# A Mamba mixer and a ternary FFN on one core: the offsets that order the steps on each engine are set anew

### Which function is being tuned?

```python
def mixer(u, W_in, conv_w, conv_b, dt_bias, A_log, Dp, norm_w, W_out):   # u: 4 x 1024 x 512 f32
    zxbcdt = u @ W_in.T                        # z 1024, x|B|C 1280, dt 16 channels
    xBC = silu(causal_conv4(xBC) + conv_b)
    dt = softplus(dt + dt_bias); A = -exp(A_log)
    # in chunks: y_diag from exp(cumsum differences), states carried from chunk to chunk,
    # y_off from the state before the chunk
    y = y_diag + y_off + Dp * x
    yg = y * silu(z); yg = yg * rsqrt(mean(yg * yg) + 1e-5)
    return (yg * norm_w) @ W_out.T

def ternary(w):
    scale = mean(|w|) + 1e-8
    return clip(round(w / scale), -1, 1) * scale

def ffn(x, W_up, W_gate, W_down):              # 512 -> 2048 -> 512
    return (silu(x @ ternary(W_up).T) * (x @ ternary(W_gate).T)) @ ternary(W_down).T

x = layernorm(u + mixer(u, ...))
out = layernorm(x + ffn(x, ...))
```

### What was edited?

Nothing is computed differently. About 200 offsets of `LAG` and `LAG0` get new values, are added or are dropped, and the counts of `keep_warm` change: six matmuls ahead of each turn (`tr`) of the first tile, none ahead of `new_state` instead of four, eleven instead of nine ahead of `y_chunk`. The core of the diff, with the offsets that move most and those of PE:

```diff
         LAG = {
             ...
             "PE": dict(
-                cb=1.0, cs=-11.8, dec=-8.0, decay=-1.8, down=1.5, dt_first=-4.0, new_state=0.4, tr=-2.1, u_scale=-1.5, ...
+                cb=1.4, cs=-13.1, dec=-9.0, decay=-0.9, down=1.9, dt_first=-4.3, new_state=-0.7, tr=-2.5, u_scale=-1.1, ...
             ...
             "ALL": dict(
-                cb=4.5, decay=-1.1, down=0.7, res=1.6, scale_z=-11.7, u_scale=-0.1, ffn_store=3.5, ...
+                cb=4.3, decay=-1.4, down=-0.3, res=-3.9, scale_z=-15.0, u_scale=0.8, ffn_store=0.1, ...
             "DVE": dict(
-                dec=5.8, dt_first=0.2, new_state=0.8, project=4.9, tr=0.9, turn_y=2.0, u_scale=3.1, xdt=-1.7, ...
+                dec=8.2, dt_first=-0.3, new_state=0.4, project=2.1, tr=6.3, turn_y=1.6, xdt=-1.6, ...
         LAG0 = {
             "ALL": dict(
+                ffw0_abs_1=-35.8, ffw0_round_6=-2.6, ffw2_round_5=-11.3, conv_4=0.8, cb_3=1.0, gate_2=1.8, ...
-                silu_1=0.2, silu_2=-17.3, silu_4=1.6, x1_norm_3=0.3, xp_9=-9.5, res=14.0, project_2=2.8, ...
+                silu_1=2.9, silu_4=2.6, silu_5=-1.3, x1_norm_3=-5.0, xp_9=-10.4, res=16.8, project_2=1.5, ...
             "DVE": dict(
-                ffw0_abs=-17.2, ffw0_abs_3=9.4, ffw1_abs=1.5, ffw2_round_7=-3.8, inx_7=-17.0, tr=-9.6, ...
+                ffw0_abs=-1.3, ffw0_abs_3=-8.8, ffw1_abs=-22.0, ffw2_round_7=-20.0, inx_7=-21.4, tr=1.0, ...
             "ACT": dict(
-                ffw1_abs_4=11.8, ffw1_round_7=-1.1, outw_2=-16.8, outw_7=-8.0, ...
+                ffw1_abs_4=-1.3, ffw1_round_7=-35.7, inx_11=25.4, outw_2=-24.9, outw_7=-21.6, ...
             ...
-        WARM = {'wsum': 0, 'tr': 0, 'y_state': 0, 'new_state': 4, 'y_chunk': 9, 'turn_y': 9, 'turn_x1': 11}
+        WARM = {'wsum': 0, 'tr': 6, 'y_state': 0, 'new_state': 0, 'y_chunk': 11, 'turn_y': 24, 'turn_x1': 1}
```

More of the change, by code:

```diff
@@ L403, in build @@
         LAG = {
[L404 to L415, removed]
@@ L416, in build @@
-            "POOL": dict(ffn_last=-1.1, new_state=-2.9, project=3.7, rms=-3.7, xs=-9.5),
-            "SP": dict(cs_split=-1.1, ffn_store=-4.2, load_uT=-0.2, res=-7.7, tr=-3.3, turn_x1=-8.3,
-                turn_y=-0.3),
+            "ALL": dict(cb=4.3, cs_split=-2.3, dec=-8.3, decay=-1.4, down=-0.3, dt_first=-0.6, ffn_last=1.1,
+                ffn_store=0.1, gate=1.7, load_uT=28.2, new_state=-3.7, res=-3.9, rms=-1.0, scale_z=-15.0,
+                silu=-0.3, skip=-1.8, tr=4.3, turn_x1=0.5, u_scale=0.8, u_split=1.2, xdt=-0.6, xp=-0.2,
+                xs=-1.3),
@@ new lines, in build @@
+            "PE": dict(cb=1.4, cs=-13.1, dec=-9.0, decay=-0.9, down=1.9, dt_first=-4.3, ffn_last=-1.4,
+                gate=-1.3, new_state=-0.7, project=-0.7, tr=-2.5, turn_x1=1.8, turn_y=0.3, u_scale=-1.1,
+                up=-1.7, y_chunk=-4.1, y_state=-3.2),
+            "DVE": dict(cb=0.4, cs=6.1, cs_split=6.8, dec=8.2, decay=-0.5, down=0.5, dt_first=-0.3,
+                dt_second=6.4, ffn_last=0.7, gate=-0.5, new_state=0.4, project=2.1, scale_z=-8.1, silu=1.2,
+                tr=6.3, turn_y=1.6, u_split=-0.8, up=2.7, xdt=-1.6, y_chunk=-3.2, y_state=-1.6),
@@ L419, in build @@
+            "ACT": dict(conv=1.9, cs=1.9, cs_split=2.5, dec=-6.8, decay=-0.4, dt_first=0.5, ffn_store=4.6,
+                gate=1.0, rms=-1.5, rms_scale=6.7, turn_x1=-0.3, turn_y=4.4, up=1.3, x1_norm=0.1, xp=3.3),
+            "POOL": dict(ffn_last=-1.2, new_state=-2.9, project=3.7, rms=-3.7, xs=-9.6),
+            "SP": dict(cs_split=-4.1, ffn_store=-3.7, load_uT=18.9, res=-15.9, tr=-26.8, turn_x1=-11.9,
+                turn_y=-9.1),
         }
         LAG0 = {
[L421 to L455, removed]
+            "ALL": dict(cb=0.7, cb_1=-0.3, cb_3=1.0, conv_0=1.9, conv_1=0.9, conv_4=0.8, conv_5=0.4,
+                conv_6=-2.4, conv_8=-0.1, cs=0.8, decay_0=-0.8, decay_1=0.1, decay_2=2.2, dt_first=2.4,
+                dt_second=0.3, ffn_store=-1.6, ffw0_abs_1=-35.8, ffw0_abs_4=0.7, ffw0_round_6=-2.6,
+                ffw1_abs=1.2, ffw1_abs_0=-0.4, ffw1_abs_1=7.9, ffw1_abs_2=-0.4, ffw1_abs_3=0.5, ffw1_round=0.3,
+                ffw1_round_5=-0.3, ffw1_round_6=-12.2, ffw2_abs_0=-1.1, ffw2_abs_2=-5.4, ffw2_abs_3=0.6,
+                ffw2_round=-0.3, ffw2_round_5=-11.3, gate=2.6, gate_1=-0.4, gate_2=1.8, gate_3=0.4, inx=-0.1,
+                inx_0=-0.5, inx_1=-0.8, inx_10=-14.2, inx_11=-1.2, inx_2=0.1, inx_6=0.4, inz=-0.5,
+                new_state=5.7, new_state_2=-0.7, new_state_3=3.7, outw_0=-2.5, outw_2=-2.9, outw_6=-2.7,
+                outw_7=0.1, project_0=1.3, project_2=1.5, project_3=0.5, res=16.8, rms=-0.5, scale_z=4.5,
+                silu_0=-0.4, silu_1=2.9, silu_3=2.2, silu_4=2.6, silu_5=-1.3, silu_6=-1.0, skip=0.6, tr_0=-1.8,
+                tr_1=5.0, tr_3=-1.1, tr_6=-2.3, tr_8=0.4, turn_x1=-0.1, u_scale=0.9, u_split=1.3, x1_norm_1=0.2,
+                x1_norm_3=-5.0, xdt_0=-0.5, xp_3=-2.7, xp_7=3.4, xp_8=-0.1, xp_9=-10.4, xs=-0.7, y_chunk_0=0.6,
+                y_chunk_1=-0.2, y_chunk_2=0.2, y_chunk_3=0.6, y_state=-2.0, y_state_0=5.9, y_state_1=0.1,
+                y_state_3=5.4),
@@ new lines, in build @@
+            "PE": dict(cb=0.7, cs=-1.0, dec=-1.1, decay=-0.8, ffw0_abs=6.3, ffw0_round=-0.3, ffw1_abs=-3.5,
+                ffw1_round=4.3, ffw2_abs=8.8, ffw2_round=-1.3, gate=0.1, inx=12.3, new_state=-0.8, turn_x1=7.7,
+                turn_y=24.3, u_scale=3.4, xw=1.0, y_chunk=-1.0, y_state=-2.7),
+            "DVE": dict(cb=-0.1, conv=-1.7, cs=0.3, dec=0.6, decay=-1.7, dt_first=0.1, dt_second=-0.6,
+                ffw0_abs=-1.3, ffw0_abs_1=0.7, ffw0_abs_2=-0.6, ffw0_abs_3=-8.8, ffw0_abs_4=2.4,
+                ffw0_round_5=-6.5, ffw0_round_8=-4.8, ffw1_abs=-22.0, ffw1_abs_0=-0.6, ffw1_abs_1=4.5,
+                ffw1_abs_2=1.0, ffw1_abs_3=-8.8, ffw1_abs_4=-18.0, ffw1_round=-0.2, ffw1_round_5=4.2,
+                ffw1_round_6=1.1, ffw1_round_7=-3.2, ffw1_round_8=-1.6, ffw2_abs=4.7, ffw2_abs_0=0.9,
+                ffw2_abs_1=-7.5, ffw2_abs_2=0.5, ffw2_abs_4=-3.1, ffw2_round=-1.7, ffw2_round_6=1.0,
+                ffw2_round_7=-20.0, ffw2_round_8=6.0, gate=1.0, inx=1.4, inx_0=-0.2, inx_1=-1.8, inx_10=-7.0,
+                inx_11=2.2, inx_2=-2.6, inx_3=-0.1, inx_5=0.1, inx_6=-2.8, inx_7=-21.4, inx_8=0.5, inx_9=2.7,
+                inz=0.3, new_state=-0.5, outw_0=-1.5, outw_1=-1.4, outw_2=-0.7, outw_4=0.1, outw_6=2.0,
+                scale_z=-5.1, silu=-0.2, tr=1.0, turn_x1=1.5, u_scale=2.4, xdt=-2.3, xw=2.5, y_chunk=0.7),
@@ new lines, in build @@
+            "ACT": dict(conv=0.1, cs=-0.7, dec=-0.4, decay=-0.7, dt_first=-1.5, ffw0_abs=-0.1,
+                ffw0_abs_1=3.1, ffw0_abs_2=-1.2, ffw0_abs_4=0.5, ffw0_round_6=-6.2, ffw0_round_7=-0.7,
+                ffw0_round_8=0.1, ffw1_abs=0.2, ffw1_abs_1=-1.4, ffw1_abs_2=-3.6, ffw1_abs_4=-1.3,
+                ffw1_round=-1.8, ffw1_round_7=-35.7, ffw1_round_8=0.9, ffw2_abs=3.7, ffw2_abs_0=-0.3,
+                ffw2_abs_4=-4.5, ffw2_round=2.4, ffw2_round_5=-1.3, ffw2_round_6=4.5, ffw2_round_7=5.7,
+                ffw2_round_8=0.1, inx=1.8, inx_0=-2.4, inx_1=-5.2, inx_10=4.5, inx_11=25.4, inx_2=-0.6,
+                inx_3=-0.6, inx_4=1.6, inx_6=1.1, inx_7=-23.9, inz=0.1, outw_0=-0.9, outw_1=-1.1, outw_2=-24.9,
+                outw_4=-2.0, outw_5=0.5, outw_6=0.7, outw_7=-21.6, rms=-0.1, rms_scale=-0.5, tr=0.6,
+                turn_y=-9.2, x1_norm=-0.3, xp=2.0),
@@ L456, in build @@
+            "POOL": dict(new_state=-9.1, project=14.0, rms=2.4, skip=2.8),
+            "SP": dict(cs_split=-6.0, ffn_store=-0.6, ffw0_abs=-13.6, ffw0_round=3.4, ffw1_abs=-12.7,
+                ffw1_round=-6.5, ffw2_abs=3.8, inx=-10.4, inz=23.3, load_uT=-2.6, outw=-11.6, res=-10.0,
+                turn_x1=-3.0, turn_y=-4.7),
         }
-        WARM = {'wsum': 0, 'tr': 0, 'y_state': 0, 'new_state': 4, 'y_chunk': 9, 'turn_y': 9, 'turn_x1': 11}
+        WARM = {'wsum': 0, 'tr': 6, 'y_state': 0, 'new_state': 0, 'y_chunk': 11, 'turn_y': 24, 'turn_x1': 1}
```

### What did one profiled run look like?

One profiled execution on the slowest core, in us unless ns is written; L12 is line 12 of the kernel. 1 busy time (PEld: TensorE's weight loads), 2 busy tenths in 40 slices (PEclk: granted clock), 3 DMA queues, 4 the chain that ended last, 5 costly groups with the idle time before them and its releaser, 6 DMA issues.

```text
span 1635.3 us, 21588 instructions
## 1 busy us (share of the span) xinstructions
PE 1541.7 (94%) x8022; PEld 801.7 (49%) x8022; DVE 1192.3 (73%) x2046; ACT 692.6 (42%) x1079; POOL 404.0 (25%) x415
## 2 busy tenths in 40 slices
PE   5569999999999999999999999999999999999998
PEld 2235554455545545455544555445544555445543
DVE  6988885768758787677867788587875778667555
ACT  5766653325523353334533255233543345333222
POOL 1035200352004600154002630045100450026201
PEclk9779999999999999999999999999999999999999
DMA  7135210022001220012100221012200121002300
GB/s 272 52 123 137 38 39 15 20 49 52 24 15 26 53 65 1 14 45 59 40 15 7 52 53 33 15 26 52 65 1 15 45 46 27 15 1 52 65 0 26
DMA packets 126983, 71.59 MB, mean 44 GB/s; under 512 B 108960, under 2 KB 109472, under 8 KB 125856
## 3 DMA queue, kind: packets, MB, share of 16 engines
q1 hardware_dynamic: 126880, 70.23, 17.0%
HBM read 36.26 MB, written 8.39 MB: 27 GB/s over the span
## 4 chain that ended last, share of the span: by engine, by line
PE 82%; DVE 11%; ACT 3%; issue 2%; SPq 1%; DMA 0%; POOL 0%; DVEq 0%; ACTq 0%; POOLq 0%
PE psF L770 24%; PE psM L609 21%; PE psF L783 12%; PE psM L757 8%; PE psM L746 7%; PE psM L736 3%; PE psF L757 2%; PE psM L725 2%; PE psM L665 2%; PE psF L714 1%; DVE work L1166 1%; DVE work L1160 1%; DVE work L1083 1%; DVE sc L831 1%; DVE work L1128 1%
## 5 line engine op out<-in xcount | busy, mean ns | idle before, releaser
L770 PE MATMUL psF<-x1T,Wup 128*128 128x512 f16 (+2 forms) x1040 | 238.9, 372 | 4.2 <-DVE work L1160 2.7
L770 PE MATMUL psF<-x1T,Wgate 128*128 128x512 f16 (+2 forms) x1040 | 238.9, 372 | 0.0
L783 PE MATMUL psF<-Wdown,hid 128*128 128x512 fp8e4 x1024 | 229.0, 379 | 0.7 <-DVE hid L1170 0.6
L609 PE MATMUL psM<-uTs,Win 128*128 128x512 f16 x960 | 219.9, 385 | 8.8 <-DVE Win L899 4.2
L1464 POOL TENSOR_TENSOR work<-xtok,dts 128x1024 f32<-128x1024 f32 x28 | 53.6, 1913 | 609.6 <-ACT xtok L1316 609.6
L609 PE MATMUL psM<-Win,uTs 128*128 128x512 f16 (+1 forms) x1152 | 193.5, 316 | 7.5 <-ACT xtok L1316 7.2
L1400 ACT ACTIVATE work<-psF,wsc 128x512 f32<-128x512 f32 x126 | 86.7, 688 | 266.5 <-PE psF L770 252.1
L1170 DVE TENSOR_TENSOR hid<-work,hid 128x512 f16<-128x512 f32 x128 | 94.3, 737 | 134.5 <-ACT hid L1391 134.5
L1014 DVE SCALAR_TENSOR_TENSOR work<-work,cw 128x512 f32<-128x512 f32 x240 | 179.8, 749 | 5.7
L783 PEld LDWEIGHTS psF<-Wdown,hid 128*128 128x128 f16 x1024 | 99.9, 98 | 119.6 <-DVE hid L1170 3.9
L770 PEld LDWEIGHTS psF<-x1T,Wgate 128*128 128x128 fp8e4 x1040 | 100.5, 98 | 117.3 <-DVE work L1160 1.6
(11 more groups left out here) (201 smaller groups left out, 2241.1 us busy)
## 6 DMA issues: line engine op xcount, KB each, us to landing
uTf<-in_uT SPq DMA_DIRECT2D x8, 1024.0 KB, 5.5
res<-in_u SPq DMA_DIRECT2D x32, 256.0 KB, 2.9
out_y<-x SPq DMA_DIRECT2D x32, 256.0 KB, 2.0
hid<-in_W_inT SPq DMA_DIRECT2D x4, 512.0 KB, 8.2
work<-in_W_inT SPq DMA_DIRECT2D x1, 2048.0 KB, 9.3
hid<-in_W_upT SPq DMA_DIRECT2D x2, 1024.0 KB, 5.9
hid<-in_W_gateT SPq DMA_DIRECT2D x2, 1024.0 KB, 6.0
hid<-in_W_downT SPq DMA_DIRECT2D x2, 1024.0 KB, 7.1
```

The lines of the kernel that those rows point to most:

```text
L609: i = mm(bank, w if channels_out else x, x if channels_out else w, start=(kd == 0 and wi == ui), stop=(kd == KD - 1 and wi == 1))
L770: ins = mm(bank[:, a:b], Wm[:, kd, e * P:(e + 1) * P], x1T[:, i, kd, a:b], start=(kd == 0 and i == 0), stop=(kd == KD - 1 and i == 1))
L783: ins = mm(bank[:, :], hid[:, i, n, c * P:(c + 1) * P], Wdown[:, h * EH + n, :], start=(n == 0 and i == 0), stop=(n == EH - 1 and i == 1))
```

### How long did it take before?

| | |
|---|---|
| time, median of 3 | 1636.69 us |
| profiled execution: its own time / its span | 1636.6 us / 1635.3 us |
| PE busy (share of the span) | 1541.7 us (94%) |
| DVE busy | 1192.3 us (73%) |
| ACT busy | 692.6 us (42%) |
| POOL busy | 404.0 us (25%) |
| chain of waits, shares | PE 82%, DVE 11%, ACT 3%, issue 2% |

### What happened to the run time?

Change in run time: -0.5%.

| | before | after |
|---|---|---|
| time, median | 1637.15 us (6 runs, 1634.74 to 1639.03) | 1628.34 us (6 runs, 1626.43 to 1631.08) |
| ratio | | 0.995 (95% interval 0.994 to 0.996) |
| profiled execution: its span | 1635.3 us | 1625.2 us |
| PE busy | 1541.7 us (94%) | 1546.9 us (95%) |
| mean granted clock | 0.984 | 0.990 |

The change made the kernel faster by 0.5%, 8.8 us by the medians. The profiled executions lie 10.1 us apart. Counted in `LAG` and `LAG0`, 171 offsets differ.

A forecast was written before the change was run, and what follows sets the result against it. The prediction took weight preparation through DVE and ACT to bound the first 163 us and PE, almost without a gap, the rest. Its terms 5 + 2 + 1 - 1 = 7 us gave 1630 us, range 1618 to 1642 us.

The forecast's parts named there:

- The first stage: First 163 us, bound by weight preparation: a better DVE and ACT order gains 5 us, mostly from weight pieces moved.
- Some 20 us of idle time: In the first 163 us: about 20 of PE's 57 us idle come before the first input arrives and stay.
- The later waits: After 163 us, decay matmuls wait 20.6 us for a PSUM bank; moved decay and `down` steps gain 2 us.
- Fewer warm-up matmuls ahead of `new_state`: Four dropped ahead of each `new_state` free 4.4 us, two more per `y_chunk` cost 1.9 us: 1 us gained.
- The six matmuls in front of each turn: Nine turns: 13.0 us of added PE work, mostly in idle time at clock 0.75: 1 us lost.
- The rival: First tile: 54 new warm-up matmuls delay projections, half of their 13 us lands, about 1643 us; slower had 0.21.

The follow-up runs named there:

- the control: The kernel before with plain copies of the same bytes in place of the 64 transposing transfers: 1637.24 us, ratio 1.0005 to the kernel before.

### Why was the prediction right?

The predicted 1630 us and the direction were right (1628.34 us measured), but the sum came out by luck in part: one term was too large by 2.5 us and another had the wrong sign and was off by 2.5 us the other way. The main cause is two groups of gains. About 5 us come from the first tile. Of these, 2.5 us come because on the scalar engine the eviction that frees the gate matmuls' PSUM bank no longer stands behind half of the output-projection weights: that exchange alone cut the wait of the gates from 7.22 to 4.77 us, and took 4.1 us off the median of a kernel that was else the same. Another 1.5 us come because the warm-up matmuls in front of the turns hold TensorE at 2.4 GHz: with them taken away again from the new order, the second weight sum and the gate matmuls were 1.5 us late. And about 1 us comes because no warm-up matmuls stand ahead of `new_state` any more. About 3 us come from three later tiles, in which `new_state` fills a wait for a PSUM bank (that exchange alone: 3.8 us less by the ratio, 3.1 us by the traces). That is 2.5 + 1.5 + 1.1 + 3.15 = 8.3 us of the 8.8 measured. The terms of this sum are read from single executions. The measured times of the runs with single parts do not add up to it: 4.1, 3.8 and 4.9 us for the two exchanges and the matmuls ahead of the turns are 12.8 us. So the parts are shown, their sizes only to 1 or 2 us. (The runs with single parts had plain copies in place of the transposing transfers, which changed the time by a ratio of 1.0005, 0.9996 to 1.0014.)

- The first stage was forecast to give 5 us, mostly because weight pieces no longer stand before mixer steps. The first output projection came 4.0 us earlier, but only 2.5 us of it by the order on an engine. The mechanism was right for that part, and the term was twice too large.
- Some 20 us of idle time were said to come before the first input has arrived. The stretch that stays is there, 19.8 us of TensorE's idle time in the first 40 us, but the reason is too narrow: TensorE's first matmuls start at 9.07 us, and later idle time in this stretch is waits for the vector engine (4.18 us for a piece of the input weights) and for others. A block of projection matmuls near 39.7 us starts at the same time before and after (39.65 and 39.69 us), so nothing was gained ahead of it.
- The later waits were forecast to give 2 us of 20.6, where decay's place later on TensorE and `down` earlier let another step pass. They gave about 3.15 us, and another step did pass: `new_state` in tiles 2, 4 and 6, whose first chunk has no `y_state` in front of it. What the forecast did not name is that new_state's own offset, 1.1 us earlier, is needed for it beside decay's 0.6 us later. `down` had no part that the traces show: one `down` step passes an `up` step in every tile, and the lead changes by less than 0.1 us in tiles 3 and 5, where that is the only exchange on TensorE. The 13.7 us of the last chunk's wait did not move.
- Fewer warm-up matmuls ahead of `new_state`, two more ahead of `y_chunk`: forecast as 1 us gained. From the first to the fourth output projection the time went from 62.88 to 61.75 us, and the counts alone in the old order gave 0.95 us there. Right.
- The six matmuls in front of each turn were forecast to cost 1 us. The sign was wrong: they gave about 1.5 us. The step that failed was to price them by their 13 us of TensorE work and leave the clock they buy as a possibility. The granted clock from 40 to 80 us was 0.75 before and 0.91 after; a block of twelve projection matmuls that took 4.43 us took 2.75, and one of thirty-six that took 9.62 us took 7.93. Without the matmuls the clock scatters: in another execution of the old order the block of twelve took 2.75 us as well, and that of thirty-six 9.23 us.
- The rival, by which these matmuls delay the first tile and the kernel takes about 1643 us, lay outside the stated range of 1618 to 1642 us although slower had a chance of 0.21. Its delay exists in the old order, but smaller: with the new counts alone the first output projection of the profiled execution started 1.4 us late, since a weight sum for the vector engine stood behind a warmed turn. The whole kernel was not slower for it (1634.97 us against 1637.24 us). The new order puts that sum ahead of the turn.
- Not in the sum at all: half-clock stretches. The profiled executions are 10.1 us apart and the medians 8.8; the execution before fell to half clock after three of its six waits of 2.2 us, the one after after two, and each costs 1.7 us. The Trainium skill, "TensorE: Matmul & The Clock Gate", Part 1 (The HAM clock gate), says of the matmuls at a kernel's start that how many of them run at the lower clock varies from run to run of one kernel. The traces agree: the first block of twelve projection matmuls, at 16 us, took 4.16, 4.57, 4.96 and 5.28 us in four executions with the same steps up to there. The same holds later in this kernel: the order after, executed once with the transposing transfers and once with plain copies, had two and five half-clock stretches between 163 us and the last 20 us.

The remaining offsets were not tried alone, the convolutions' and most single pieces' among them; the sum leaves about 0.5 us for all of them, which is within the scatter of the runs.

### What carries over to other kernels?

Where an engine is full, look for the single step that another engine waits for and what stands in front of it in that queue: moving 2.5 us of work that nobody waits for behind it gave 2.5 us. Where a full engine waits for a buffer, a step of its own that needs no such buffer goes into the gap. Price warm-up matmuls by what the next real matmuls then cost, and keep small results that another engine waits for ahead of them. When terms of a forecast are judged one by one, a total that comes out right can still hide two errors that cancel.

### What did the runs show of the hardware?

A TensorE that was busy for 98% of the time (1421.7 of 1452 us from 163 us on) still lost its clock: after a single wait of 2.2 us the next matmuls sometimes ran at 1.2 GHz, twelve of them mostly in 4.2 to 4.4 us instead of 2.75 us, and the clock was back at 2.4 GHz right behind them. In the eight profiled executions it happened after two, three or four of the six equal waits. Each such stretch costs about 1.7 us, and runs of one kernel differ by a few such steps (the control: 1634.56 to 1638.85 us, the longer runs at the lower mean granted clock, 0.980 against 0.986); that this is all of their scatter is not shown. Replacing 64 transposing transfers by plain copies of the same bytes changed nothing that can be measured (ratio 1.0005, 0.9996 to 1.0014).
